# Latent attention: the copy out of PSUM on ScalarE, division and residual sum on GpSimd

## The chip, the cores and the metric

The kernel runs on one core of a Trainium2 chip. The time is the device time of one execution in microseconds (us); of several runs the median is given.

## What is computed

The reference is a two-layer perceiver over 16 sequences of 64 latents of width 256: cross-attention, latent attention, a routed feed-forward, cross-attention, a state-space mixer and a mixture of experts, each with a layer norm ahead of it and a residual sum behind it. The change lies in the latent attention of the first layer, 16 heads of width 16:

```python
scores = jnp.einsum('bhqd,bhkd->bhqk', q, k) * scale
causal = jnp.triu(jnp.full((t, t), -jnp.inf, dtype=scores.dtype), k=1)
attn = jax.nn.softmax(scores + causal, axis=-1)
ctx = jnp.einsum('bhqk,bhkd->bhqd', attn, v_c)
out = jnp.einsum('bhtd,od->bhto', ctx, W_O)
return out.transpose(0, 2, 1, 3).reshape(b, t, d)
```

and then `x = x + ...` and the layer norm of the feed-forward. The output product with W_O is joined to the value weights beforehand, so that what comes out of the mixing of values only lacks the division by the softmax's sum.

## The kernel before

The 1024 rows (16 x 64) are 8 tiles of 128, two sequences each; tile j is `xt[:, j, :]`. The kernel is written out by engine: in each block every engine has its own list of instructions, in the order of the code, and the lists meet only at semaphores. All engines enter a block after the one before has ended on all of them.

The block in question (from line 934) treats the tiles in turn. For tile j:

- TensorE: `scores` writes the masked scores of 16 heads to two of four PSUM banks (bank pair u = j % 2); `turn` transposes the exponentials (8 matmuls against the identity into banks 4 and 5); `mix` multiplies them with the values into bank 6 + u. For each pair of heads that gives 34 columns: 16 mixed values and the sum of the exponentials, twice. TensorE's order is scores of tile j+1, turn j, mix j. After the last tile it transposes the normalised rows (`norm_turn`) for the feed-forward.
- VectorE: `soft` takes the row maximum of each head (L991) and subtracts it on the way to SBUF (L994). `norm` of the tile before takes the reciprocal of the sums (L1001) and multiplies it with the mixed values (L1003), both from PSUM. Then VectorE waits for the residual sum of tile j-2 and takes that tile's layer-norm statistics (`norm_stats`, recorded as L78). Behind the loop stand the variances of the first six tiles (`norm_moments`), the division of the last tile, the statistics of the last two, and the normalisation (`norm_apply`, L95).
- ScalarE: exponential (L1024, in place in `la_sm`), and two copies of transposed exponentials from PSUM to `la_pT` (L1030). After the loop it copies the transposed rows (`norm_copies`, L111).
- GpSimd: adds the mixed values of a tile to `xt` (L941), and takes the inverse roots of the variances as a power (`norm_roots`, L91), for six tiles at once ahead of the last sum and for two behind it.

Buffers are doubled by u = j % 2: `la_sm`, `la_mx`, `la_pT`, `la_rden`, `la_av`, and the PSUM banks. The semaphores that matter: `s_av` (mixing done), `s_nm` (mixed values of a tile out of PSUM; TensorE waits for it before it mixes two tiles later into the same bank), `s_ad` (residual sum done).

Of the kernel before, what the change touches and what calls it, by code (L numbers as in the profile page):

```python
# [8 lines left out]
ALU = mybir.AluOpType  # L9
# [3 lines left out]
P = 128  # L13
B, S, D = 16, 64, 256
T = B * S
NT = T // P
# [5 lines left out]
H0, HD0 = 16, 16  # L22
NPAIR = H0 // 2
# [9 lines left out]
def bc(ap, axis, n):  # L33
    shape = list(ap.shape)
    shape.insert(axis, n)
    return ap.unsqueeze(axis).broadcast_to(shape)
def wait(eng, sem, value):
    if isinstance(value, int) and value <= 0:
        return
    eng.wait_ge(sem, value)  # L40
def perceiver(nc, a, out):
    with ExitStack() as ctx:
# [4 lines left out]
        ps = ctx.enter_context(nc.psum_tensor("ps", [P, 8, 512], F32))  # L47
# [686 lines left out]
        def latent_and_ffn(w, prep, x1, sem):  # L734
# [11 lines left out]
            def latent_attention():  # L746
# [27 lines left out]
                with nc.Block(no_gpsimd_drain=True) as block:  # L774
                    @block.sync
                    def _(sp):
                        issue(sp, WF.loads)
                        for r in range(SPARE):
                            t0, t1 = T * 8 // P + r * NT, min(T * 8 // P + r * NT + NT, MOST_TILES)
                            sp.dma_start(y_rows[t0 * P:t1 * P, :], a["x"].rearrange("b s d -> (b s) d")[0:(t1 - t0) * P, :]).then_inc(s_spare, 16)  # L780
# [140 lines left out]
                mx = own("mx", [P, 2, H0])  # L921
                pT = own("pT", [P, 2, NPAIR, P])
                rden = own("rden", [P, 2, H0])
                av = own("av", [P, 2, H0, HD0])
                s_sc = sem("la_scores_done")
                s_sb = sem("la_max_subtracted")
# [3 lines left out]
                s_av = sem("la_av_done")  # L930
# [3 lines left out]
                with nc.Block(no_gpsimd_drain=True) as block:  # L934
                    @block.gpsimd
                    def _(pool):
                        for j in range(NT):
                            if j == NT - 1:
                                norm_roots(pool, following, 0)
                            pool.wait_ge(s_nm, j + 1)  # L940
                            nc.gpsimd.tensor_tensor(xt[:, j, :], xt[:, j, :], av[:, j % 2, :, :].rearrange("p h d -> p (h d)"),  # L941
                                                    ALU.add).then_inc(s_ad, 1)
                        norm_roots(pool, following, 1)
                    @block.tensor
                    def _(pe):
                        def scores(j):
                            u = j % 2
                            wait(pe, s_sb, j - 1)
                            for h in range(DH):
                                for b in range(2):  # L950
                                    tk = slice((2 * j + b) * S, (2 * j + b + 1) * S)
                                    for r in range(2):
                                        rows = slice(64 * r, 64 * r + 64)
                                        dst = ps[64 * b:64 * b + 64, 2 * u + r, h * 4 * S:(h + 1) * 4 * S]
                                        pe.matmul(dst, identb[rows, rows], bc(causalb[rows, :], 1, 4), start=True, stop=False)
                                        mm = pe.matmul(dst, qn[rows, h, tk], kz[rows, h, :, tk], start=False, stop=True)
                            mm.then_inc(s_sc, 1)
                        def turn(j):
                            u = j % 2
                            pe.wait_ge(s_ex, j + 1)  # L960
                            for g in range(2):
                                wait(pe, s_pc, 2 * j + g - 1)
                                for i in range(4):
                                    mm = pe.transpose(ps[:, 4 + g, i * P:(i + 1) * P],
                                                      sm[:, u, g, i // 2, 2 * (i % 2):2 * (i % 2) + 2, :].rearrange("p h k -> p (h k)"), ident[:])
                                mm.then_inc(s_pt, 1)
                        def mix(j):
                            u = j % 2
                            pe.wait_ge(s_pc, 2 * j + 2)
                            wait(pe, s_nm, j - 1)  # L970
                            for g in range(2):
                                for i in range(4):
                                    hp = 4 * (i // 2) + 2 * g + i % 2
                                    for b in range(2):
                                        mm = pe.matmul(ps[64 * b:64 * b + 64, 6 + u, hp * 34:hp * 34 + 34], pT[:, u, 4 * g + i, 64 * b:64 * b + 64],
                                                       vz[:, 2 * j + b, hp, :], start=True, stop=True)
                            mm.then_inc(s_av, 1)
                        scores(0)
                        for j in range(NT):
                            if j + 1 < NT:  # L980
                                scores(j + 1)
                            turn(j)
                            mix(j)
                        norm_turn(pe, following, 0, NT)
                    @block.vector
                    def _(dve):
                        def soft(j):
                            u = j % 2
                            dve.wait_ge(s_sc, j + 1)
                            sc = ps[:, 2 * u:2 * u + 2, :].rearrange("p r (x k) -> p (r x) k", k=S)  # L990
                            nc.vector.tensor_reduce(mx[:, u, :], sc, AX, ALU.max)  # L991
                            wait(dve, s_pt, 2 * (j - 1))
                            dve.drain()
                            nc.vector.tensor_tensor(sm[:, u, :, :, :, :].rearrange("p r h e k -> p (r h e) k"), sc, bc(mx[:, u, :], 2, S),  # L994
                                                    ALU.subtract).then_inc(s_sb, 1)
                        def norm(j):
                            u = j % 2
                            dve.wait_ge(s_av, j + 1)
                            wait(dve, s_ad, j - 1)
                            o = ps[:, 6 + u, 0:NPAIR * 34].rearrange("p (x d) -> p x d", d=17)  # L1000
                            nc.vector.reciprocal(rden[:, u, :], o[:, :, 16])  # L1001
                            dve.drain()
                            nc.vector.tensor_tensor(av[:, u, :, :], o[:, :, 0:HD0], bc(rden[:, u, :], 2, HD0), ALU.mult).then_inc(s_nm, 1)  # L1003
                        for j in range(NT):
                            soft(j)
                            if j >= 1:
                                norm(j - 1)
                            if j >= 2:
                                dve.wait_ge(s_ad, j - 1)
                                norm_stats(j - 2)  # L1010
                        norm_moments(dve, following, 0, 6)
                        norm(NT - 1)
                        dve.wait_ge(s_ad, NT - 1)
                        norm_stats(NT - 2)
                        dve.wait_ge(s_ad, NT)
                        norm_moments(dve, following, 1, NT - 1)
                        norm_apply(dve, following, 0)
                        norm_apply(dve, following, 1)
                    @block.scalar
                    def _(act):  # L1020
                        for j in range(NT):
                            u = j % 2
                            act.wait_ge(s_sb, j + 1)
                            nc.scalar.activation(sm[:, u, :, :, :, :].rearrange("p r h e k -> p (r h e k)"),  # L1024
                                                 sm[:, u, :, :, :, :].rearrange("p r h e k -> p (r h e k)"), ACT.Exp,
                                                 scale=float(HD0) ** -0.5).then_inc(s_ex, 1)
                            wait(act, s_av, j - 1)
                            for g in range(2):
                                act.wait_ge(s_pt, 2 * j + g + 1)
                                nc.scalar.copy(pT[:, u, 4 * g:4 * g + 4, :],  # L1030
                                               ps[:, 4 + g, :].rearrange("p (i t) -> p i t", i=4)).then_inc(s_pc, 1)
                        norm_copies(act, following, 0, NT)
                st.close()
            def routed_ffn(first, second, joined):
# [1336 lines left out]
```

## Time and profile before

| what | us |
|---|---|
| median of 3 runs | 880.91 (877.93 to 882.81) |
| the profiled execution, its own time | 887.02 |
| its span, first to last instruction | 885.2 |
| TensorE busy in the span | 686.7 (78%) |
| VectorE busy | 443.7 (50%) |
| ScalarE busy | 245.3 (28%) |
| GpSimd busy | 254.1 (29%) |

The profile is that of one execution. PE is TensorE, DVE VectorE, ACT ScalarE, POOL GpSimd. In a time line each row gives the start in us from the span's start, the duration, the line of the kernel, the operation with the tiles that it writes and reads, and in brackets for how long the engine had been idle and what ended that. The block of the change lies between 195 and 245 us.

### The profile page before, as it was taken

The page shows a single profiled execution, that of the slowest core. Times are in us where ns is not written, and L with a number is a line of the kernel's source. Part 1 is how long each engine was busy: PE and PEld are TensorE (multiplying, and loading weights), DVE is VectorE, ACT ScalarE, POOL GpSimd, SP SyncE. Part 2 cuts the span into 40 slices and gives each one's busy share as a digit, 9 for nine tenths or more (in the row PEclk, how much of TensorE's full clock was granted, in tenths as well). Part 3 has the DMA queues.
Part 4 walks back from the last instruction along what each step waited for, and adds up shares of the span by engine and source line. Part 5 has one row for each costly group of instructions (what it writes and reads, how often), then busy time and mean ns, then how long its engine had stood idle before and what let it go on. Part 6 is the DMA issues. An engine that isn't in the chain of part 4 may idle for free. (4 is left out here: it accounts for less than half of the span.)

```text
span 885.2 us, 18944 instructions
## 1 busy us (share of the span) xinstructions
PE 686.7 (78%) x6640; PEld 472.5 (53%) x6640; DVE 443.7 (50%) x1121; ACT 245.3 (28%) x471; POOL 254.1 (29%) x289
## 2 busy tenths in 40 slices
PE   5699998977666899899899978797649889994000
PEld 4356565545534456456644467685438778882000
DVE  4333234576673643232346559857943334446923
ACT  1212121564452212121124544203322223331000
POOL 1002000201241120000000445512316445567775
PEclk9899999898776799999889955577788999997555
DMA  9999995580087779998109943001077998996334
GB/s 336 394 412 343 401 411 226 190 286 2 1 309 241 308 306 366 395 391 345 36 7 201 193 111 76 4 2 48 1 193 256 327 307 254 318 319 207 89 101 124
DMA packets 70888, 195.62 MB, mean 221 GB/s; under 512 B 11832, under 2 KB 43552, under 8 KB 65824
## 3 DMA queue, kind: packets, MB, share of 16 engines
q1 hardware_dynamic: 42688, 156.62, 50.4%
q0 software_dynamic: 6816, 18.62, 7.3%
q10 hardware_dynamic: 21312, 19.41, 6.7%
q8 instruction: 46, 0.75, 0.4%
q14 instruction: 26, 0.21, 0.1%
HBM read 181.05 MB, written 21.95 MB: 229 GB/s over the span
## 5 line engine op out<-in xcount | busy, mean ns | idle before, releaser
L2171 POOL DMA_INDIRECT moe_xg<-xn_rows,moe_idx x78 | 74.1, 950 | 81.2 <-DVE moe_idx L2073 71.4
L2181 POOL DMA_INDIRECT moe_yg<-y_rows,moe_sloti x64 | 67.9, 1061 | 19.8 <-issue 18.6
L1475 POOL TENSOR_TENSOR ss_dec<-ss_dec,ss_cT 128x256 f32<-128x256 f32 x48 | 39.7, 862 | 91.5 <-ACT ss_dec L1430 51.0
L2089 DVE TENSOR_TENSOR moe_hidT<-moe_silu,ps 128x128 f32<-128x128 f32 (+1 forms) x64 | 20.3, 317 | 78.4 <-ACT moe_silu L2141 60.1
L1288 PE MATMUL ps<-xnT,w_win 128*128 128x512 f32 x128 | 58.3, 614 | 0.0
L302 PE MATMUL ps<-x0ctxT,x0qcur 128*64 128x512 f32 (+1 forms) x256 | 46.8, 519 | 8.9 <-issue 6.7
L327 PE MATMUL ps<-x1ctxN,x1pT 128*64 128x256 f32 (+1 forms) x416 | 48.2, 390 | 6.7 <-issue 6.1
L1320 PE MATMUL ps<-ss_dec 64*64 64x32 f32 (+2 forms) x1792 | 45.6, 255 | 8.2 <-issue 5.9
L91 POOL TENSOR_TENSOR rstd<-vare,neghalf 128x2 f32<-128x2 f32 (+1 forms) x10 | 11.2, 1124 | 134.3 <-DVE vare L87 134.3
L2141 ACT ACTIVATE moe_silu<-ps 128x128 f32<-128x128 f32 (+1 forms) x64 | 19.3, 302 | 106.7 <-PE ps L2042 58.4
L327 PE MATMUL ps<-x0ctxN,x0pT 128*64 128x256 f32 (+1 forms) x416 | 46.5, 380 | 2.2 <-issue 1.6
L302 PE MATMUL ps<-x1ctxT,x1qcur 128*64 128x512 f32 (+1 forms) x256 | 46.9, 520 | 1.0 <-POOL x1qcur L568 1.0
L1320 PEld LDWEIGHTS ps<-ss_dec 64*64 64x64 f32 (+2 forms) x1792 | 39.6, 172 | 13.9 <-issue 8.0
L327 PEld LDWEIGHTS ps<-x1ctxN,x1pT 128*64 128x64 f32 (+1 forms) x416 | 32.8, 141 | 20.3 <-issue 9.4
L2125 DVE SCALAR_TENSOR_TENSOR xt<-moe_yg,moe_w,xt 128x256 f32<-128x256 f32 x64 | 26.5, 480 | 29.5 <-DMA moe_yg<-y_rows,moe_sloti 29.2
L2042 PE MATMUL ps<-moe_xgT,e_shared_gate_up_weights 128*128 128x192 f32 x224 | 41.2, 327 | 0.0
L1288 PEld LDWEIGHTS ps<-xnT,w_win 128*128 128x128 f32 x128 | 24.9, 198 | 30.2 <-issue 29.8
L2023 PE MATMUL ps<-ident,moe_xg 128*128 128x128 f32 x156 | 32.2, 289 | 10.7 <-DMA moe_xg<-xn_rows,moe_idx 10.6
L1548 DVE COPY_PREDICATED ss_gm<-w_c_lvl,ps 128x128 f32<-128x128 int32 (+1 forms) x80 | 30.8, 384 | 19.1 <-ACT ss_gm L1444 13.6
L2042 PE MATMUL ps<-moe_xgT,moe_gate_up_weights 128*128 128x128 f32 x288 | 39.5, 282 | 0.0
L327 PEld LDWEIGHTS ps<-x0ctxN,x0pT 128*64 128x64 f32 (+1 forms) x416 | 30.6, 137 | 16.3 <-issue 3.8
L302 PEld LDWEIGHTS ps<-x0ctxT,x0qcur 128*64 128x64 f32 x256 | 17.3, 140 | 39.4 <-issue 39.4
(398 smaller groups left out, 1391.0 us busy)
## 6 DMA issues: line engine op xcount, KB each, us to landing
x0ctxT<-ctx_T SPq DMA_DIRECT2D x8, 3202.0 KB, 18.9
x1ctxT<-ctx_T SPq DMA_DIRECT2D x8, 3202.0 KB, 12.8
x0ctxN<-ctx SPq DMA_DIRECT2D x8, 3072.0 KB
x1ctxN<-ctx SPq DMA_DIRECT2D x8, 3072.0 KB
y_rows<-moe_ysb ACTq DMA_DIRECT2D x78, 128.0 KB
moe_gate_up_weights<-moe_gate_up SPq DMA_DIRECT2D x36, 256.0 KB, 4.3
e_shared_gate_up_weights<-moe_gate_up SPq DMA_DIRECT2D x28, 256.0 KB, 4.6
ss_dec<-seg_rows SPq DMA_DIRECT2D x8, 768.0 KB, 17.0
```

The costliest lines, as they stand in the source:

```text
L302: mm = pe.matmul(ps[64 * b:64 * b + 64, n, 0:k1 - k0], qcur[:, u, h, 64 * b:64 * b + 64], ctxT[:, u, b, h, k0:k1], start=h == 0, stop=h == ...
L327: mm = pe.matmul(ps[64 * b:64 * b + 64, 6, 0:D], pT[0:k, u, c, 64 * b:64 * b + 64], ctxN[0:k, u, b, c, :], start=c == 0, stop=c == NC_ - 1)
L1288: mm = pe.matmul(ps[:, 2 * slot[i] + n, :], win[:, h, m * P:(m + 1) * P], xnT[:, h, n * 512:(n + 1) * 512], start=h == 0, stop=h == DH - 1)
L1320: return pe.matmul(dst, f, g, start=True, stop=True)
L1475: e.tensor_tensor(f, f, g, ALU.mult).then_inc(s, 1)
L1548: ins = nc.vector.copy_predicated(old, bc(mask, 1, 4), new)
L2023: mm = pe.transpose(ps[:, TURNED[m % 3], h * P:(h + 1) * P], xg[:, m, h * P:(h + 1) * P], ident[:])
L2042: mm = pe.matmul(ps[:, PRODUCT[place % 3], x * w:(x + 1) * w], weights[:, h, x * FE:(x + 1) * FE], xgT[:, h, col:col + w], start=h == 0, s ...
L2089: nc.vector.tensor_tensor(hidT[:, col:col + w], silu[:, col:col + w], ps[:, PRODUCT[place % 3], w:2 * w], ALU.mult).then_inc(s_hh, tiles)
L2125: ins = nc.vector.scalar_tensor_tensor(xt[:, j, :], yg[:, k, j, :], w8[:, j, k:k + 1], xt[:, j, :], ALU.mult, ALU.add)
L2171: nc.gpsimd.indirect_dma_start(out=xg[:, m, :], out_offset=None, in_=xn_rows, in_offset=bass.IndirectOffsetOnAxis(ap=idx[:, m:m + 1], axis ...
L2181: nc.gpsimd.indirect_dma_start(out=yg[:, k, j, :], out_offset=None, in_=y_rows[0:MOST_TILES * P, :], in_offset=bass.IndirectOffsetOnAxis(a ...
```

## The change

VectorE loses `norm`. ScalarE gets `keep`, which copies the 272 columns of mixed values and sums of a tile from PSUM to a new buffer `la_avs` in SBUF; it stands behind the exponential of the next tile. GpSimd takes the reciprocal of the sums as a power with exponent -1 (line 945 of the new kernel), multiplies it with the values (947) and adds to `xt` (949), with a drain between the steps. `s_nm` is now counted by ScalarE's copy, and the copy waits for the sum of tile j-2 before it writes the same half of `la_avs`.

```diff
@@ -921,6 +921,8 @@
                 mx = own("mx", [P, 2, H0])
                 pT = own("pT", [P, 2, NPAIR, P])
                 rden = own("rden", [P, 2, H0])
+                negone = own("negone", [P, H0])
+                avs = own("avs", [P, 2, NPAIR * 2, 17])
                 av = own("av", [P, 2, H0, HD0])
                 s_sc = sem("la_scores_done")
                 s_sb = sem("la_max_subtracted")
@@ -934,10 +936,16 @@
                 with nc.Block(no_gpsimd_drain=True) as block:
                     @block.gpsimd
                     def _(pool):
+                        nc.gpsimd.memset(negone[:], -1.0)
+                        pool.drain()
                         for j in range(NT):
                             if j == NT - 1:
                                 norm_roots(pool, following, 0)
                             pool.wait_ge(s_nm, j + 1)
+                            nc.gpsimd.tensor_tensor(rden[:, j % 2, :], avs[:, j % 2, :, 16], negone[:], ALU.pow)
+                            pool.drain()
+                            nc.gpsimd.tensor_tensor(av[:, j % 2, :, :], avs[:, j % 2, :, 0:HD0], bc(rden[:, j % 2, :], 2, HD0), ALU.mult)
+                            pool.drain()
                             nc.gpsimd.tensor_tensor(xt[:, j, :], xt[:, j, :], av[:, j % 2, :, :].rearrange("p h d -> p (h d)"),
                                                     ALU.add).then_inc(s_ad, 1)
                         norm_roots(pool, following, 1)
@@ -993,23 +1001,12 @@
                             dve.drain()
                             nc.vector.tensor_tensor(sm[:, u, :, :, :, :].rearrange("p r h e k -> p (r h e) k"), sc, bc(mx[:, u, :], 2, S),
                                                     ALU.subtract).then_inc(s_sb, 1)
-                        def norm(j):
-                            u = j % 2
-                            dve.wait_ge(s_av, j + 1)
-                            wait(dve, s_ad, j - 1)
-                            o = ps[:, 6 + u, 0:NPAIR * 34].rearrange("p (x d) -> p x d", d=17)
-                            nc.vector.reciprocal(rden[:, u, :], o[:, :, 16])
-                            dve.drain()
-                            nc.vector.tensor_tensor(av[:, u, :, :], o[:, :, 0:HD0], bc(rden[:, u, :], 2, HD0), ALU.mult).then_inc(s_nm, 1)
                         for j in range(NT):
                             soft(j)
-                            if j >= 1:
-                                norm(j - 1)
                             if j >= 2:
                                 dve.wait_ge(s_ad, j - 1)
                                 norm_stats(j - 2)
                         norm_moments(dve, following, 0, 6)
-                        norm(NT - 1)
                         dve.wait_ge(s_ad, NT - 1)
                         norm_stats(NT - 2)
                         dve.wait_ge(s_ad, NT)
@@ -1018,17 +1015,23 @@
                         norm_apply(dve, following, 1)
                     @block.scalar
                     def _(act):
+                        def keep(j):
+                            act.wait_ge(s_av, j + 1)
+                            wait(act, s_ad, j - 1)
+                            nc.scalar.copy(avs[:, j % 2, :, :].rearrange("p h d -> p (h d)"), ps[:, 6 + j % 2, 0:NPAIR * 34]).then_inc(s_nm, 1)
                         for j in range(NT):
                             u = j % 2
                             act.wait_ge(s_sb, j + 1)
                             nc.scalar.activation(sm[:, u, :, :, :, :].rearrange("p r h e k -> p (r h e k)"),
                                                  sm[:, u, :, :, :, :].rearrange("p r h e k -> p (r h e k)"), ACT.Exp,
                                                  scale=float(HD0) ** -0.5).then_inc(s_ex, 1)
-                            wait(act, s_av, j - 1)
+                            if j >= 1:
+                                keep(j - 1)
                             for g in range(2):
                                 act.wait_ge(s_pt, 2 * j + g + 1)
                                 nc.scalar.copy(pT[:, u, 4 * g:4 * g + 4, :],
                                                ps[:, 4 + g, :].rearrange("p (i t) -> p i t", i=4)).then_inc(s_pc, 1)
+                        keep(NT - 1)
                         norm_copies(act, following, 0, NT)
                 st.close()
             def routed_ffn(first, second, joined):
```

GpSimd's list, the whole stage, before:

```order
L941 TENSOR_TENSOR xt<-xt,la_av 128x256 x7
L91 TENSOR_TENSOR rstd<-vare,neghalf 128x6
L941 TENSOR_TENSOR xt<-xt,la_av 128x256
L91 TENSOR_TENSOR rstd<-vare,neghalf 128x2
L934 UNCONDITIONAL_BRANCH
```

and the end of it with the change, from the sixth tile on:

```order
L949 TENSOR_TENSOR xt<-xt,la_av 128x256
L945 TENSOR_TENSOR la_rden<-la_avs,la_negone 128x16
L947 TENSOR_TENSOR la_av<-la_avs,la_rden 128x256
L949 TENSOR_TENSOR xt<-xt,la_av 128x256
L91 TENSOR_TENSOR rstd<-vare,neghalf 128x6
L945 TENSOR_TENSOR la_rden<-la_avs,la_negone 128x16
L947 TENSOR_TENSOR la_av<-la_avs,la_rden 128x256
L949 TENSOR_TENSOR xt<-xt,la_av 128x256
L91 TENSOR_TENSOR rstd<-vare,neghalf 128x2
```

Each tile has three instructions in place of one, and the roots of the first six tiles still stand ahead of the last tile's.

VectorE's list at the same place, before, two tiles:

```order
L991 TENSOR_REDUCE la_mx<-ps 128x16
L994 TENSOR_TENSOR la_sm<-ps,la_mx 128x1024
L1001 RECIPROCAL la_rden<-ps 128x16
L1003 TENSOR_TENSOR la_av<-ps,la_rden 128x256
L78 BN_STATS stats<-xt 128x6
L991 TENSOR_REDUCE la_mx<-ps 128x16
L994 TENSOR_TENSOR la_sm<-ps,la_mx 128x1024
```

and with the change:

```order
L999 TENSOR_REDUCE la_mx<-ps 128x16
L1002 TENSOR_TENSOR la_sm<-ps,la_mx 128x1024
L78 BN_STATS stats<-xt 128x6
L999 TENSOR_REDUCE la_mx<-ps 128x16
L1002 TENSOR_TENSOR la_sm<-ps,la_mx 128x1024
```

The statistics, which wait for GpSimd's sum, stand directly behind the subtraction, and the next maximum behind them.

ScalarE's list, with the change:

```order
L1025 ACTIVATE la_sm<-la_sm 128x1024
L1021 COPY la_avs<-ps 128x272
L1032 COPY la_pT<-ps 128x512 x2
L1025 ACTIVATE la_sm<-la_sm 128x1024
L1021 COPY la_avs<-ps 128x272
L1032 COPY la_pT<-ps 128x512 x2
```

The copy of the tile before is new; it stands between a tile's exponential and the copies of its transposes.

## Rows read from the trace of the kernel before

**Rows 1.** The page: the span of the profiled execution.
```profile
span 885.2 us, 18944 instructions
```

**Rows 2.** Windows: stretch, its length, busy us (instructions) by engine, TensorE clock, DMA.
```profile
188.00:195.20 7.20, 3.43 (x80) 2.73 (x80) 6.79 (x16) 5.68 (x10) 0.00 (x0) 1.00 0.96 312
...
211.30:232.00 20.70, 16.77 (x324) 12.80 (x320) 17.39 (x25) 10.10 (x16) 3.64 (x5) 1.00 0.01 2
```

**Rows 3.** TensorE's time line: start, us, instruction, idle before it and its releaser.
```profile
210.28 1.13 PE L975 MATMUL ps<-la_vz,la_pT 128*64 128x34 f32 x32 [0.68 <-ACT la_pT L1030]
...
218.61 1.13 PE L975 MATMUL ps<-la_vz,la_pT 128*64 128x34 f32 x32 [0.79 <-ACT la_pT L1030]
219.67 0.32 PE L955 MATMUL ps<-la_causalb,la_identb 64*64 64x256 bf16 x4
...
220.90 1.09 PE L964 MATMUL ps<-ident,la_sm 128*128 128x128 f32 x8
222.77 1.13 PE L975 MATMUL ps<-la_vz,la_pT 128*64 128x34 f32 x32 [0.78 <-ACT la_pT L1030]
...
235.68 1.93 PE L975 MATMUL ps<-la_vz,la_pT 128*64 128x34 f32 x32 [0.68 <-ACT la_pT L1030]
```

**Rows 4.** VectorE's time line, the same stage.
```profile
216.88 1.23 DVE L991 TENSOR_REDUCE la_mx<-ps 128x16 f32<-128x1024 f32 x1 [0.17 <-PE ps L956]
218.18 1.22 DVE L994 TENSOR_TENSOR la_sm<-ps,la_mx 128x1024 f32<-128x1024 f32 x1
219.79 0.26 DVE L1001 RECIPROCAL la_rden<-ps 128x16 f32<-128x16 f32 x1 [0.38 <-PE ps L975]
220.12 0.43 DVE L1003 TENSOR_TENSOR la_av<-ps,la_rden 128x256 f32<-128x256 f32 x1
220.51 0.43 DVE L78 BATCH_NORM_STATS2 stats<-xt 128x6 f32<-128x256 f32 x1
221.05 1.22 DVE L991 TENSOR_REDUCE la_mx<-ps 128x16 f32<-128x1024 f32 x1
...
239.25 0.43 DVE L82 BATCH_NORM_STATS2 stats<-xt 128x6 f32<-128x256 f32 x1 [0.50 <-POOL xt L941]
```

**Rows 5.** GpSimd's time line, the same stage.
```profile
220.62 0.73 POOL L941 TENSOR_TENSOR xt<-xt,la_av 128x256 f32<-128x256 f32 x1 [3.43 <-DVE la_av L1003]
...
234.26 1.34 POOL L91 TENSOR_TENSOR rstd<-vare,neghalf 128x6 f32<-128x6 f32 x1 [0.44 <-DVE vare L87]
238.50 0.72 POOL L941 TENSOR_TENSOR xt<-xt,la_av 128x256 f32<-128x256 f32 x1 [2.89 <-DVE la_av L1003]
```

**Rows 6.** ScalarE's time line, the same stage.
```profile
210.66 1.06 ACT L1024 ACTIVATE la_sm<-la_sm 128x1024 f32<-128x1024 f32 x1 [0.43 <-DVE la_sm L994]
...
219.44 1.06 ACT L1024 ACTIVATE la_sm<-la_sm 128x1024 f32<-128x1024 f32 x1 [0.88 <-DVE la_sm L994]
221.65 1.07 ACT L1030 COPY la_pT<-ps 128x512 f32<-128x512 f32 x2 [1.15 <-PE ps L964]
...
241.34 3.36 ACT L111 COPY xnT<-ps 128x256 f32<-128x256 f32 x8 [5.71 <-PE ps L104]
```

**Rows 7.** GpSimd's groups by shape: count, busy us, mean ns, idle before.
```profile
L1475 POOL TENSOR_TENSOR ss_dec<-ss_dec,ss_cT 128x256 f32<-128x256 f32 x48 | 39.7, 862 | 91.5 <-ACT ss_dec L1430 51.0 <-ACT ss_dec L1440 40.5
```

**Rows 8.** GpSimd's time line: two steps, the second waiting for the first.
```profile
169.41 0.33 POOL L916 MEMSET la_vz<- 64x128 f32 x1
169.80 0.33 POOL L918 MEMSET la_vz<- 64x128 f32 x1
```

**Rows 9.** GpSimd's time line, earlier in the kernel: three powers.
```profile
17.86 1.69 POOL L91 TENSOR_TENSOR rstd<-vare,neghalf 128x6 f32<-128x6 f32 x1 [1.09 <-DVE vare L87]
...
152.13 1.33 POOL L91 TENSOR_TENSOR rstd<-vare,neghalf 128x6 f32<-128x6 f32 x1 [41.62 <-DVE vare L87]
162.82 0.69 POOL L91 TENSOR_TENSOR rstd<-vare,neghalf 128x2 f32<-128x2 f32 x1 [9.36 <-DVE vare L87]
```

**Rows 10.** VectorE's time line, beside the first of these powers.
```profile
17.68 0.69 DVE L442 TENSOR_TENSOR x0prob<-xn,x0joined_biases 128x512 f32<-128x512 f32 x1
```

## The prediction

> **What bounds the kernel now.** I read the page's span first [rows 1], to know against what the sum is made: 885.2 us on one core; the execution took 887.02 us, 1.8 us of it around the span. That execution is 6.1 us above the median of the three runs (880.91), so I add my difference to the median at the end. The change touches one stage, so I read that stage. In the table of stretches [rows 2] its steady part, 211.3 to 232.0 us, has TensorE at granted clock 1.00 (2.4 GHz) and DMA at 0.01: no transfer is involved.
>
> Then the time lines of one period. On TensorE [rows 3] the mixing of one tile starts at 218.61, the next at 222.77: 4.16 us per tile, filled with mixing, scores of the next tile, transposes, and 0.78 us of waiting for ScalarE's copies of the transposes. The reader is to see that no row of TensorE in this period waits for VectorE. VectorE [rows 4] does the opposite: its maximum waits 0.17 us for the scores, its reciprocal 0.38 us for the mixing. So TensorE with ScalarE's copies sets the pace, and VectorE's division, though it stands in the loop, costs nothing there. GpSimd [rows 5] adds for 0.73 us in each period and is otherwise idle. The end of the stage is a chain: last mixing, division, last sum (over at 238.50 + 0.72 = 239.22), statistics at 239.25 [rows 4, 5]. What follows, the routed feed-forward with its loads, is entered by all engines after this stage: DMA was at rest in it, and no earlier load runs on. I therefore pass any delay of the last sum through to the end of the kernel one to one.
>
> **The change, part by part.** *VectorE* loses eight reciprocals (0.26 us) and eight products (0.43 us) [rows 4]. In the steady part that is worth nothing, for the waits on TensorE grow instead.
>
> *ScalarE* gains one copy of 128x272 out of PSUM per tile. Eight copies of 128x256 take 3.36 us [rows 6], 0.42 each, so 0.45 by columns. It stands behind the exponential, which ends at 219.44 + 1.06 = 220.50; the next work there starts at 221.65 [rows 6]. It fits into that gap, so nothing.
>
> *GpSimd* gains, per tile, a power over 16 columns and a product over 128x256, with drains between. The product: the plain sum of that size takes 0.72 us [rows 5], the strided products in the state space 0.86 [rows 7]; its first operand has gaps and its second is spread, so I take 0.80, with these ends. A dependent step on GpSimd starts 0.06 us after the one before (169.41 + 0.33 to 169.80) [rows 8]; I take that for a drain. The power is the large unknown. With nothing beside it, it takes 0.69 us for 2 columns and 1.33 for 6 [rows 9]: 0.16 a column. Carried on to 16 columns that is 0.69 + 14 x 0.16 = 2.93 us, which I take. From below it is at least the 1.33 of 6 columns; from above, by the row of 1.69 us [rows 9], (1.69 - 0.69) / 4 = 0.25 a column, or 4.19. So one tile occupies GpSimd for T = 2.93 + 0.06 + 0.80 + 0.06 + 0.72 = **4.57 us** (2.97 to 5.83), against a period of 4.16. GpSimd becomes the slowest engine of the stage.
>
> VectorE now product 0.43 against GpSimd 0.72 to 0.86 is the first place for a rule. The Trainium skill (GPSIMD Engine Reference, Engine selection) says elementwise work with two inputs belongs on VectorE, as GpSimd is about twice as slow. By it the product would be an estimated 0.86, T 4.63 and the total about 0.5 us more than mine.
>
> *The wait that turns it into a loop.* VectorE stays in program order: behind the subtraction of tile j it waits for the sum of tile j-2 before that tile's statistics, and the maximum of tile j+1 is queued behind. So GpSimd's sum now holds VectorE, that holds the exponential, and the copy of tile j stands behind the exponential of tile j+1. From one sum to GpSimd's next start but one: statistics 0.03 after the sum [rows 4, 5], 0.43, gap to the maximum 0.11, maximum and subtraction 216.88 to 219.40, 2.52 [rows 4], 0.04 to the exponential, 1.06 [rows 6], copy 0.45, 0.07 to GpSimd [rows 4, 5]: 4.71 us. Two tiles thus take 4.71 + T, one (4.71 + 4.57) / 2 = **4.64 us**, just over GpSimd's own 4.57 + 0.03. TensorE waits for the exponential then, and gets no slower otherwise.
>
> *The sum.* The mixing of tile 1 ends at 211.41 [rows 3], but its copy waits for exponential 2, 210.66 + 1.06 = 211.72 [rows 6]; with 0.45 and 0.07 GpSimd starts tile 1 at 212.24 and ends it at 216.81. Five periods of 4.64 bring the sum of tile 6 to 240.01. The inverse roots of the first six tiles come next on GpSimd, 1.34 us [rows 5] with a gap of 0.03: 241.38. The last tile then ends at 241.38 + 0.03 + 4.57 = 245.98, against 239.22: **+6.8 us**. What is late next is the statistics of the last tile, the normalisation, the transposes and the feed-forward, each by as much. Against this execution that is 893.8; against the median **887.7 us**, or +0.8%. About 0.5% (4.4 us) is what a measurement of this kernel can tell from no change.
>
> The ends: with 1.33 us for the power, T is 2.97 and the loop (4.71 + 2.97) / 2 = 3.84, so TensorE keeps the pace. Exponential 7 ends near 219.44 + 3 x 4.16 + 1.06 = 232.98, GpSimd is through tile 6 and the roots at about 237.9, and only the last tile counts: mixing to 237.61 [rows 3], 0.05, copy 0.45, 0.07, T: 241.15, **+1.9**. With 4.19, T is 5.83, GpSimd alone sets the pace: 212.24 + 7 x 5.83 + 7 x 0.03 + 1.37 = 254.6, **+15.4**.
>
> **Rivals.** *GpSimd keeps pace (no change that can be measured).* Two points make my straight line; if wider powers are cheaper by the column, it bends. It decides at T = 4.0, a power of 2.4 us: (4.71 + 4.00) / 2 = 4.36, and the same sum gives 212.24 + 4.00 + 5 x 4.36 + 1.37 + 4.03 = 243.4, +4.2. Below that the tail alone remains, down to +1.9: 882.8 to 885.1 us. For it: only 2 and 6 columns are seen. Against: three times the columns already cost 1.9 times as much, and nothing in the two rows shows a bend.
>
> *VectorE holds up GpSimd.* The power of 6 columns takes 1.69 us where VectorE's two-input product [rows 10] runs beside it, 1.33 elsewhere: 0.36 more. If the subtraction does the same to each tile, T is 4.93, GpSimd's own pace wins, and the last sum ends at 212.24 + 7 x 4.93 + 7 x 0.03 + 1.37 = 248.3, +9.1; if the statistics do it too, T is 5.29 and it is +11.6 (890.0 to 892.5 us). Against: the subtraction takes its large operand from PSUM, and the sums beside statistics keep their 0.72 to 0.73 us. The Trainium skill (SBUF — State Buffer, SBUF: two separate sides) has a VectorE operation with two SBUF inputs lock GpSimd's reads out; the slow power agrees (1.69 against 1.33) [rows 9, 10], and a subtraction with one operand in PSUM would by that rule not count.
>
> *TensorE loses its clock.* Its waits grow from 0.78 to about 1.3 us per period. At half clock the mixing takes 1.93 instead of 1.13 us [rows 3], 1.7 times; 3.4 us of work become 5.8, a period 6.5, and five periods add 9 us to my figure: about +16, 897 us. Against: from 188.0 to 195.2 us it was busy under half the time, and the clock stayed at 1.00 [rows 2].
>
> *Faster.* Were VectorE the pace, 0.7 us less per period would give back 5 us and the tail would take 2 of it; its two waits [rows 4] speak against it.
>
> **How the numbers follow.** The forecast, between +5 and +9, gets 0.53; GpSimd keeping pace 0.22; contention 0.18; the lost clock 0.04; faster 0.03, which is mostly the scatter of the runs. Predicted is the likeliest, 887.7. The range goes from +1.6 (882.5) to +13 (894.0): it takes in the lower bound, the contention and most of the upper bound, and leaves out the clock and the last part of the dear power. Slower by over 0.5%: 0.53 + 0.18 + 0.04 = 0.75; within: 0.22; faster: 0.03.
>
> **What would show it.** In the changed profile the power over 16 columns should take near 2.9 us and the product 0.8; GpSimd should be busy almost without a gap from about 212 to 246 us; VectorE should be waiting for the sum ahead of the statistics; mixings should follow each other at 4.6 us, with TensorE waiting for the exponential ahead of the transposes, and the last sum should end near 246. It would be wrong if the power took under 2.4 us, if TensorE's period stayed at 4.16, or if the delay at the end of this stage were absorbed before the end of the kernel.

## The result and the profile after

| | median of 20 runs, us | lowest to highest |
|---|---|---|
| before | 881.04 | 874.24 to 890.01 |
| changed | 889.80 | 883.83 to 897.54 |

The ratio is 1.0104, with a 95% interval of 1.0084 to 1.0125: slower by 9.2 us (7.4 to 11.0). Predicted were +6.8 us and 887.7 us, with a range of 882.5 to 894.0. The profiled execution took 889.90 us, so it lies at the median this time:

```profile
span 888.1 us, 18956 instructions
```

GpSimd's groups by shape, in the changed kernel (count, busy us, mean ns of one, idle time before):

```profile
L945 POOL TENSOR_TENSOR la_rden<-la_avs,la_negone 128x16 f32<-128x16 f32 x8 | 23.3, 2911 | 11.2 <-ACT la_avs L1021 11.2
...
L949 POOL TENSOR_TENSOR xt<-xt,la_av 128x256 f32<-128x256 f32 x8 | 5.8, 725 | 1.1
...
L947 POOL TENSOR_TENSOR la_av<-la_avs,la_rden 128x256 f32<-128x256 f32 x8 | 5.0, 620 | 1.5 <-issue 0.5
```

The power over 16 columns takes 2.91 us, the product 0.62, the sum 0.73 as in [rows 5]. The time line of GpSimd shows them one behind the other. The first line is VectorE's first maximum, from which the stage is counted below:

```profile
196.89 1.23 DVE L999 TENSOR_REDUCE la_mx<-ps 128x16 f32<-128x1024 f32 x1 [1.75 <-PE ps L964]
...
211.38 2.91 POOL L945 TENSOR_TENSOR la_rden<-la_avs,la_negone 128x16 f32<-128x16 f32 x1 [1.21 <-ACT la_avs L1021]
214.43 0.62 POOL L947 TENSOR_TENSOR la_av<-la_avs,la_rden 128x256 f32<-128x256 f32 x1
215.20 0.72 POOL L949 TENSOR_TENSOR xt<-xt,la_av 128x256 f32<-128x256 f32 x1
215.88 2.91 POOL L945 TENSOR_TENSOR la_rden<-la_avs,la_negone 128x16 f32<-128x16 f32 x1
...
220.38 2.91 POOL L945 TENSOR_TENSOR la_rden<-la_avs,la_negone 128x16 f32<-128x16 f32 x1
...
238.09 0.72 POOL L949 TENSOR_TENSOR xt<-xt,la_av 128x256 f32<-128x256 f32 x1
238.77 1.33 POOL L91 TENSOR_TENSOR rstd<-vare,neghalf 128x6 f32<-128x6 f32 x1
240.08 2.90 POOL L945 TENSOR_TENSOR la_rden<-la_avs,la_negone 128x16 f32<-128x16 f32 x1
243.12 0.62 POOL L947 TENSOR_TENSOR la_av<-la_avs,la_rden 128x256 f32<-128x256 f32 x1
243.88 0.72 POOL L949 TENSOR_TENSOR xt<-xt,la_av 128x256 f32<-128x256 f32 x1
```

From the power of one tile to that of the next it is 4.50 us (215.88 to 220.38), without idle time. Tiles 1 to 6, then the roots of six tiles (238.77), then the last tile: its sum starts at 243.88 and ends at 244.60. In [rows 5] it started at 238.50.

VectorE, whose rows answer to [rows 4]:

```profile
215.96 0.43 DVE L78 BATCH_NORM_STATS2 stats<-xt 128x6 f32<-128x256 f32 x1 [1.93 <-POOL xt L949]
216.30 1.21 DVE L999 TENSOR_REDUCE la_mx<-ps 128x16 f32<-128x1024 f32 x1
217.58 1.23 DVE L1002 TENSOR_TENSOR la_sm<-ps,la_mx 128x1024 f32<-128x1024 f32 x1
220.46 0.43 DVE L78 BATCH_NORM_STATS2 stats<-xt 128x6 f32<-128x256 f32 x1 [1.65 <-POOL xt L949]
...
244.64 0.43 DVE L82 BATCH_NORM_STATS2 stats<-xt 128x6 f32<-128x256 f32 x1 [5.36 <-POOL xt L949]
```

The statistics (L78) wait 1.65 us for GpSimd's sum, and the next maximum stands behind them. On ScalarE ([rows 6]) the copy for GpSimd follows the exponential and takes 0.37 to 0.39 us:

```profile
218.84 1.06 ACT L1025 ACTIVATE la_sm<-la_sm 128x1024 f32<-128x1024 f32 x1 [1.62 <-DVE la_sm L1002]
219.80 0.37 ACT L1021 COPY la_avs<-ps 128x272 f32<-128x272 f32 x1
...
237.99 0.39 ACT L1021 COPY la_avs<-ps 128x272 f32<-128x272 f32 x1 [2.03 <-PE ps L983]
```

TensorE ([rows 3]) now waits for the exponential ahead of the transposes (L972), and its mixings (L983) follow each other after 4.50 us instead of 4.16:

```profile
217.27 1.13 PE L983 MATMUL ps<-la_vz,la_pT 128*64 128x34 f32 x32 [0.72 <-ACT la_pT L1032]
...
219.95 1.09 PE L972 MATMUL ps<-ident,la_sm 128*128 128x128 f32 x8 [0.33 <-ACT la_sm L1025]
221.77 1.13 PE L983 MATMUL ps<-la_vz,la_pT 128*64 128x34 f32 x32 [0.73 <-ACT la_pT L1032]
...
236.01 1.93 PE L983 MATMUL ps<-la_vz,la_pT 128*64 128x34 f32 x32 [0.68 <-ACT la_pT L1032]
```

Its clock stayed up meanwhile (the table of stretches, columns as in [rows 2], the granted clock third from the end), and GpSimd was busy for 19.1 of 20.7 us:

```profile
211.30:232.00 20.70, 15.98 (x300) 12.19 (x296) 12.85 (x14) 10.69 (x19) 19.09 (x13) 1.00 0.01 2
```

### The profile page after: what moved, and what is told of

It reads as the page before. It is cut to its first block and busy times, and to the rows that moved or that the text cites. A ratio compares the mean times of both kernels' runs of the same rounds, so it can differ in the third digit from the quotient of the medians.

```text
span 888.1 us, 18956 instructions
## 1 busy us (share of the span) xinstructions
PE 685.3 (77%) x6640; PEld 472.7 (53%) x6640; DVE 438.4 (49%) x1105; ACT 246.4 (28%) x479; POOL 278.9 (31%) x306
## 5 line engine op out<-in xcount | busy, mean ns | idle before, releaser
L2184 POOL DMA_INDIRECT moe_yg<-y_rows,moe_sloti x64 | 64.9, 1014 | 19.8 <-issue 18.9
L91 POOL TENSOR_TENSOR rstd<-vare,neghalf 128x2 f32<-128x2 f32 (+1 forms) x10 | 11.2, 1123 | 133.5 <-DVE vare L87 133.5
L327 PE MATMUL ps<-x0ctxN,x0pT 128*64 128x256 f32 (+1 forms) x416 | 46.6, 381 | 3.9 <-issue 3.3
L327 PEld LDWEIGHTS ps<-x1ctxN,x1pT 128*64 128x64 f32 (+1 forms) x416 | 32.7, 141 | 19.9 <-issue 9.0
L2026 PE MATMUL ps<-ident,moe_xg 128*128 128x128 f32 x156 | 32.5, 291 | 11.2 <-DMA moe_xg<-xn_rows,moe_idx 10.3
```

The costliest lines, as they stand in the source:

```text
L327: mm = pe.matmul(ps[64 * b:64 * b + 64, 6, 0:D], pT[0:k, u, c, 64 * b:64 * b + 64], ctxN[0:k, u, b, c, :], start=c == 0, stop=c == NC_ - 1)
L2026: mm = pe.transpose(ps[:, TURNED[m % 3], h * P:(h + 1) * P], xg[:, m, h * P:(h + 1) * P], ident[:])
L2184: nc.gpsimd.indirect_dma_start(out=yg[:, k, j, :], out_offset=None, in_=y_rows[0:MOST_TILES * P, :], in_offset=bass.IndirectOffsetOnAxis(a ...
```

## The experiments

Beside the twenty runs of the change, the runs were made in three sets (no_power, tail_spin, recip_vector and split_mix; twin, spin_early, stats_later and spin_six; the other four), and each set is compared with runs of the kernel before on the same chip. "Stage" is the time from the first maximum on VectorE to the start of the last sum on GpSimd, read in the profiled execution of each kernel; "whole" is the difference of the executions' times in us, worked out as the ratio less one, times the median of before, with its 95% interval.

| kernel | stage, us | whole, us |
|---|---|---|
| before, first profile | 40.5 | |
| twin (the kernel before again) | 38.9 | +2.3 (-0.5 to +5.1) |
| spin_early | 39.0 | -0.5 (-2.6 to +1.6) |
| the change | 47.0 | +9.2 (+7.4 to +11.0) |
| after_twin (the change again) | 46.7 | +9.7 (+4.8 to +14.5) |
| stats_later | 47.0 | +12.2 (+9.5 to +15.0) |
| no_power | 38.8 | +14.8 (+11.4 to +18.2) |
| recip_vector | 39.5 | +4.1 (+1.8 to +6.6) |
| tail_spin | 46.6 | +9.9 (+6.1 to +13.7) |
| spin_six | 55.8 | +21.7 (+18.3 to +25.2) |
| spin_twelve | 74.3 | +36.2 (+31.7 to +40.7) |
| split_mix | 36.1 | -2.4 (-5.0 to +0.3) |
| ahead | 36.8 | -1.0 (-3.9 to +1.8) |
| ahead_recip | 32.7 | -4.0 (-7.0 to -1.0) |

**Is it the power?** In no_power the reciprocal is left out of the changed kernel:

```diff
...
-                        nc.gpsimd.memset(negone[:], -1.0)
+                        nc.gpsimd.memset(rden[:], 1.0 / 32)
...
-                            nc.gpsimd.tensor_tensor(rden[:, j % 2, :], avs[:, j % 2, :, 16], negone[:], ALU.pow)
-                            pool.drain()
```

> Leaves out the reciprocal of the softmax sums: a constant 1/32 stands in its place, set once; the copy by ScalarE, the product, the sum and their drains stay. If GpSimd's own length per tile (4.50 us in the changed trace, of which the power is 2.91 and its gap 0.14) sets the pace, GpSimd needs 1.45 us per tile, TensorE goes back to 4.16 us per tile, and the last sum comes about 0.5 us later than in the kernel before: +0 to +1 us on the whole. If part of the loss lies outside this stage or in the copy by ScalarE (the 20 runs lost about 9 us, the stage about 5.4 to 6.3), about +3 us stay.

```profile
196.70 1.23 DVE L996 TENSOR_REDUCE la_mx<-ps 128x16 f32<-128x1024 f32 x1 [1.75 <-PE ps L961]
...
235.49 0.72 POOL L946 TENSOR_TENSOR xt<-xt,la_av 128x256 f32<-128x256 f32 x1
```

The stage is at 38.8 us, as in twin: with the power everything that the stage had lost is gone. The whole says nothing of that. Other values reach the experts, the routing comes out differently, and the number of tiles there is taken from the data: GpSimd makes 84 gathers of rows for the experts,

```profile
L2171 POOL DMA_INDIRECT moe_xg<-xn_rows,moe_idx x84 | 79.6, 948 | 87.7 <-DVE moe_idx L2073 75.3 <-issue 12.4
```

against 78 in the changed kernel:

```profile
L2174 POOL DMA_INDIRECT moe_xg<-xn_rows,moe_idx x78 | 73.8, 946 | 82.0 <-DVE moe_idx L2076 72.5 <-issue 9.6
```

With a data-dependent stage behind the edit, the whole can't be timed with wrong numbers in it. So the same was asked with the division kept, by recip_vector: VectorE takes the reciprocal from ScalarE's copy, a tile later, and GpSimd multiplies and adds.

```diff
...
-                            pool.wait_ge(s_nm, j + 1)
-                            nc.gpsimd.tensor_tensor(rden[:, j % 2, :], avs[:, j % 2, :, 16], negone[:], ALU.pow)
-                            pool.drain()
+                            pool.wait_ge(s_dn, j + 1)
...
+                        def denom(j):
+                            dve.wait_ge(s_nm, j + 1)
+                            nc.vector.reciprocal(rden[:, j % 2, :], avs[:, j % 2, :, 16]).then_inc(s_dn, 1)
...
                             if j >= 2:
-                                dve.wait_ge(s_ad, j - 1)
-                                norm_stats(j - 2)
-                        norm_moments(dve, following, 0, 6)
+                                denom(j - 2)
+                            if j >= 3:
+                                dve.wait_ge(s_ad, j - 2)
+                                norm_stats(j - 3)
+                        denom(NT - 2)
+                        dve.wait_ge(s_ad, 6)
+                        norm_moments(dve, following, 0, 5)
+                        denom(NT - 1)
...
```

> The changed kernel with the reciprocal back on VectorE, from ScalarE's copy in SBUF, one tile later, and the statistics one tile later still; GpSimd keeps product and sum. GpSimd needs 1.45 us per tile. By the theory of GpSimd's pace: TensorE at 4.16 us per tile, last sum about 0.7 us later than before, +0 to +1.5 us. If ScalarE's copy or VectorE's waits for it hold the loop, TensorE's period is above 4.3 us and the whole +2 us or more.

The stage is 39.5 us, 0.6 above twin, and TensorE's mixings are 4.10 us apart. Ahead of the last sum GpSimd pauses for 0.53 us, where such a gap is 0.15 elsewhere (last section); that is 0.4 of the 0.6:

```profile
217.13 1.13 PE L979 MATMUL ps<-la_vz,la_pT 128*64 128x34 f32 x32 [0.73 <-ACT la_pT L1036]
...
221.23 1.13 PE L979 MATMUL ps<-la_vz,la_pT 128*64 128x34 f32 x32 [0.72 <-ACT la_pT L1036]
...
236.32 0.72 POOL L945 TENSOR_TENSOR xt<-xt,la_av 128x256 f32<-128x256 f32 x1 [0.53 <-issue]
```

So the copy on ScalarE and the product on GpSimd cost next to nothing in the stage; the power was its loss. The whole, +4.1 us, is above the 1.5 us that were expected at most; its interval begins at 1.8. For the whole it is therefore not shown that all of the loss goes with the power. The surplus isn't in the stage; more on it below.

**GpSimd alone, or the loop over VectorE?** The prediction took the statistics' wait for a loop with 4.64 us a tile. stats_later takes that wait out of the way of the maximum:

```diff
-                            if j >= 2:
-                                dve.wait_ge(s_ad, j - 1)
-                                norm_stats(j - 2)
-                        norm_moments(dve, following, 0, 6)
+                            if j >= 3:
+                                dve.wait_ge(s_ad, j - 2)
+                                norm_stats(j - 3)
+                        dve.wait_ge(s_ad, 6)
+                        norm_moments(dve, following, 0, 5)
```

> The changed kernel; VectorE takes the statistics of a tile one tile later, so that its wait for GpSimd's sum no longer stands ahead of the next maximum. If GpSimd alone sets the pace (4.50 us per tile in the changed trace), VectorE and TensorE run ahead, GpSimd stays at 4.50 and the last sum comes as in the changed kernel: within 1 us of it, +8 to +10 us against the kernel before. If the loop over VectorE, ScalarE and GpSimd holds the pace, as the prediction had it, the sums come closer together and 1 to 2 us come back.

TensorE is back at 4.10 us a tile and done with the last mixing at 234.95:

```profile
217.70 1.13 PE L983 MATMUL ps<-la_vz,la_pT 128*64 128x34 f32 x32 [0.73 <-ACT la_pT L1033]
...
221.80 1.13 PE L983 MATMUL ps<-la_vz,la_pT 128*64 128x34 f32 x32 [0.73 <-ACT la_pT L1033]
...
233.82 1.13 PE L983 MATMUL ps<-la_vz,la_pT 128*64 128x34 f32 x32 [0.73 <-ACT la_pT L1033]
```

GpSimd isn't helped by it. Its powers stay 4.50 us apart, and the last sum starts 47.0 us after the first maximum, as before this edit:

```profile
216.31 2.91 POOL L945 TENSOR_TENSOR la_rden<-la_avs,la_negone 128x16 f32<-128x16 f32 x1
...
220.81 2.91 POOL L945 TENSOR_TENSOR la_rden<-la_avs,la_negone 128x16 f32<-128x16 f32 x1
...
244.31 0.72 POOL L949 TENSOR_TENSOR xt<-xt,la_av 128x256 f32<-128x256 f32 x1
```

The wait on VectorE slows VectorE and TensorE, but the end of the stage is GpSimd's alone. That the loop sets the pace, as the prediction had it, is refuted. The whole, +12.2 us, lies above the 8 to 10 us that were expected, with an interval from 9.5.

**Does a delay at the end of the stage pass through one to one?** tail_spin is the kernel before with three powers of 16 columns, whose result nobody reads, ahead of the last sum; spin_six has six, spin_twelve twelve, and spin_early has the three at the start of the block, where GpSimd idles.

```diff
...
                             if j == NT - 1:
                                 norm_roots(pool, following, 0)
+                                for _ in range(3):
+                                    pool.drain()
+                                    nc.gpsimd.tensor_tensor(spun[:], fours[:], neghalf[:, 0:H0], ALU.pow)
```

> The kernel before, with three powers of 16 columns on GpSimd, into a buffer that nobody reads, between the inverse roots of the first six tiles and the last sum. Steady part unchanged. Three times 2.91 us and 0.14 us of gap are 9.2 us; the roots end at 235.6, so the last sum would end near 245.5 instead of 239.2, +6.3 us. If a delay of the last sum passes through one to one: +6.3 us on the whole. If later stages make more of it: +8 to +9. If they absorb some: under +4.

spin_early:

```diff
                     def _(pool):
+                        nc.gpsimd.memset(fours[:], 4.0)
+                        for _ in range(3):
+                            pool.drain()
+                            nc.gpsimd.tensor_tensor(spun[:], fours[:], neghalf[:, 0:H0], ALU.pow)
                         for j in range(NT):
```

> The kernel before, with the three powers of tail_spin at the start of the block, where GpSimd waits for 10 us anyway (9.2 us of work). Same instructions as tail_spin, none of them on the path. If only the delay of the last sum costs time: 0, within 2 us. If GpSimd's longer list of instructions itself costs what tail_spin, recip_vector and the changed kernel lost beyond their stage: about +3 us.

> As tail_spin, with six powers: the last sum another 9.0 us later, 15 us later than in the kernel before. One to one: +15 us, so 9 us above tail_spin. If later stages make more of a delay, by the factor that tail_spin showed (9.9 for 6.3): +23. If tail_spin's surplus is an offset: +18.

> As tail_spin, with twelve powers: the last sum 18 us later than in spin_six, 33 to 35 us later than in the kernel before. One to one with at most the 2 us that the unchanged kernel showed against itself: +33 to +37. If later stages make 1.4 times as much of every delay, as tail_spin and spin_six could be read: +46.

GpSimd's time line in tail_spin has the three powers between roots and sum:

```profile
233.66 1.34 POOL L91 TENSOR_TENSOR rstd<-vare,neghalf 128x6 f32<-128x6 f32 x1 [0.43 <-DVE vare L87]
235.16 8.98 POOL L945 TENSOR_TENSOR la_spun<-la_fours,neghalf 128x16 f32<-128x16 f32 x3 [0.17 <-issue]
244.11 0.72 POOL L947 TENSOR_TENSOR xt<-xt,la_av 128x256 f32<-128x256 f32 x1
```

Stages longer than twin's by 7.6, 16.9 and 35.4 us gave wholes longer by 9.9, 21.7 and 36.2. The largest delay decides: at 1.4 times it would have been +46 or more, and its interval ends at 40.7. So a delay passes through about one to one. spin_six taken alone would not say so: its interval begins at 18.3, above the 16.9 of its stage. spin_early, with the same instructions off the path, costs nothing (-0.5), so the longer list on GpSimd is no cost in itself.

What is left is a surplus of 1 to 5 us in the whole over the stage, in the three spins, in recip_vector, in stats_later and in the change; twin, where nothing is changed, shows +2.3, within its interval of nothing, in the set that stats_later and spin_six belong to. The profiled executions show how far the part behind the stage scatters. From the start of the last sum to the end of the span it takes 646.7 us in the first profile of before and 640.2 in twin, the same kernel, and 644.2 in the change, 646.1 in recip_vector, 639.4 in spin_six and 639.5 in spin_twelve. One kernel thus differs there by 6.5 us from one execution to another, more than any surplus. A small cost behind the stage is not excluded by that, but no trace shows one.

> The kernel before, nothing changed: what one kernel against itself gives here, and a second profiled execution of it. Any theory: 0, within the interval. Its profiled execution should be near the median of 881 us, and show where the 887 us of the first one were lost.

> The changed kernel, nothing altered, beside the others on one chip. Any theory: +7 to +11 us against the kernel before; its profiled execution should have the stage from the first maximum to the last sum at 47 us again, with GpSimd at 4.50 us per tile.

**What the first profile of before hid.** twin took 879.55 us under the profiler, the first execution 887.02. Part of it is in this very stage: 38.9 against 40.5 us. The table of stretches, kernel before, first execution, over the end of the stage:

```profile
232.00:237.60 5.60, 4.11 (x48) 3.46 (x44) 1.70 (x10) 2.16 (x3) 2.06 (x2) 0.59 0.01 3
```

and twin:

```profile
232.00:237.60 5.60, 3.00 (x68) 2.54 (x64) 3.03 (x14) 2.13 (x3) 2.19 (x3) 1.00 0.01 3
```

In the first the clock had fallen to 0.59 in the mean, in twin it was 1.00 (2.4 GHz). So the last transposes took 1.97 us in the first,

```profile
233.04 1.97 PE L964 MATMUL ps<-ident,la_sm 128*128 128x128 f32 x8 [0.82 <-ACT la_sm L1024]
```

and the last mixing 1.93 [rows 3]; in twin they took 1.09 and 1.13:

```profile
233.61 1.09 PE L964 MATMUL ps<-ident,la_sm 128*128 128x128 f32 x8 [0.82 <-ACT la_sm L1024]
235.48 1.13 PE L975 MATMUL ps<-la_vz,la_pT 128*64 128x34 f32 x32 [0.78 <-ACT la_pT L1030]
```

Why the clock fell in one of the two the traces don't show: TensorE had waited 0.82 us for the exponential ahead of these transposes in both. It is no rare case. In the six executions of kernels that are alike up to the last tile (before, twin and the four spins) the last mixing took 1.13 us once, 1.40 to 1.43 three times and 1.93 twice, in before and in spin_six. Twin's first maximum and its last sum:

```profile
198.56 1.22 DVE L991 TENSOR_REDUCE la_mx<-ps 128x16 f32<-128x1024 f32 x1 [1.75 <-PE ps L956]
...
237.49 0.72 POOL L941 TENSOR_TENSOR xt<-xt,la_av 128x256 f32<-128x256 f32 x1 [1.31 <-DVE la_av L1003]
```

In the changed kernel the last mixing took 1.93 us, too, but nobody waits for it: it is over at 237.94, its copy at 238.38, and GpSimd takes up the last tile only at 240.08.

**A version that beats both.** If TensorE's wait for ScalarE's copies was the pace of the kernel before, it can be shortened or filled. split_mix waits for each copy ahead of its half of the mixing:

```diff
-                            pe.wait_ge(s_pc, 2 * j + 2)
                             wait(pe, s_nm, j - 1)
                             for g in range(2):
+                                pe.wait_ge(s_pc, 2 * j + g + 1)
```

> The kernel before, where the mixing of a tile waits for ScalarE's first copy ahead of its first half and for the second copy ahead of its second half, instead of both ahead of both. If TensorE with the wait for the copies (0.78 us per tile) sets the pace, as the prediction reads it, about 0.5 us per tile come back: period near 3.7, -3 to -4 us on the whole. If VectorE were the pace (its waits of 0.17 and 0.38 us used up), the period stays at 4.1 or above and the whole within 1 us.

The mixings follow each other after 3.80 us in the mean (215.69 to 234.68 in five), near the 3.7 that were expected, for TensorE still waits 0.39 us for the first copy. The stage is 2.8 us shorter than twin's; the whole, -2.4 us, is just short of clear. ahead fills the wait with the scores of a later tile:

```diff
                         scores(0)
+                        scores(1)
                         for j in range(NT):
-                            if j + 1 < NT:
-                                scores(j + 1)
                             turn(j)
+                            if j + 2 < NT:
+                                scores(j + 2)
                             mix(j)
```

> The kernel before, with TensorE's scores two tiles ahead: transposes of tile j, scores of tile j+2, mixing of tile j, so that ScalarE's copies run under the scores. If TensorE with its wait for the copies sets the pace, that wait (0.78 us) goes and VectorE, with about 3.6 us of work per tile, becomes the pace: 0.5 us less per tile, -3.5 to -4.5 us on the whole. If VectorE's order (it waits for the mixing between two tiles) holds the loop, the period stays near 4 us: within 1 us.

The rival was right here: the whole moved by -1.0 us only, though the stage of the profiled execution is 2.2 us shorter than twin's. VectorE's reciprocal waits for the mixing (0.88 us at 220.10), and two tiles take 8.1 us (215.65 to 223.79):

```profile
215.65 0.26 DVE L1002 RECIPROCAL la_rden<-ps 128x16 f32<-128x16 f32 x1
...
220.10 0.26 DVE L1002 RECIPROCAL la_rden<-ps 128x16 f32<-128x16 f32 x1 [0.88 <-PE ps L975]
...
223.79 0.26 DVE L1002 RECIPROCAL la_rden<-ps 128x16 f32<-128x16 f32 x1 [0.18 <-PE ps L975]
...
231.13 1.93 PE L975 MATMUL ps<-la_vz,la_pT 128*64 128x34 f32 x32 [0.68 <-ACT la_pT L1031]
```

That is 4.07 us a tile, hardly less than 4.16. What this execution gains it has gained at the start: its second sum starts 11.2 us after the first maximum, twin's 14.3 us. And its last two mixings took 1.93 us each, at a granted clock of 0.72 from 222.0 to 232.0 us, so its stage of 36.8 us has a loss of clock in it; whether the other executions had it too is not on record.

ahead_recip does the same to recip_vector, where VectorE doesn't wait for the mixing:

> recip_vector (copy on ScalarE, reciprocal on VectorE, product and sum on GpSimd) with the scores two tiles ahead. VectorE has some 3.1 us of work per tile, GpSimd 1.45, TensorE 3.4: TensorE sets the pace. By the theory that the power alone was dear, and not the division of labour: period near 3.5, 0.6 us less per tile than before, the tail 0.5 us longer: -4 to -5 us. If the copy on ScalarE or the longer chain of handovers is what costs: no faster than ahead, and above -2 us.

TensorE goes from mixing (L979) to the next transposes (L968) without a wait, 3.31 us a tile:

```profile
214.73 1.13 PE L979 MATMUL ps<-la_vz,la_pT 128*64 128x34 f32 x32
215.79 1.09 PE L968 MATMUL ps<-ident,la_sm 128*128 128x128 f32 x8
...
218.04 1.13 PE L979 MATMUL ps<-la_vz,la_pT 128*64 128x34 f32 x32
```

The stage is 32.7 us, 6.2 less than twin's, and the whole -4.0 us (-7.0 to -1.0), the only one of these versions whose interval lies below nothing; it is faster than the kernel before and, by more, than the changed one. It keeps the change's copy on ScalarE and product on GpSimd, and only has the reciprocal back on VectorE.

## Why the prediction was right, and where it was off

**The pace.** That GpSimd becomes the slowest engine was right, for the reason given. The power carried on from 2 and 6 columns was put at 2.93 us and took 2.91 in all eight tiles. The product took 0.62 us, not the 0.80 between two rows, less even than the plain sum; a step behind a drain started 0.14 us after the end of the one before (214.29 to 214.43), not 0.06. These errors nearly cancel: 4.50 us a tile for 4.57. The row of 0.69 us that the line started from [rows 9] was not one "with nothing beside it": VectorE worked on a tile from PSUM from 162.65 on. The line held all the same.

**The loop.** The step "VectorE's wait turns it into a loop of 4.64 us" failed. The terms were right in kind, but 4.71 us was too long: the maximum starts 0.34 us after the statistics (215.96 to 216.30), where 0.54 had been summed from rows in which it waited; the copy starts 0.10 before the exponential's noted end and takes 0.37, not 0.45. From the sum's end at 215.92 to the copy's at 220.17 and the 0.07 to GpSimd it is 4.32 us, so the loop would take (4.32 + 4.50) / 2 = 4.41, less than GpSimd's own 4.50. stats_later confirmed it.

**The sum.** From the first maximum at 198.04 the prediction had the last sum start at 245.26, 47.2 us; it took 47.0 and 46.7. That this is so close is luck in part: GpSimd began tile 1 after 14.5 us instead of 14.2, the six tiles took 27.4 us instead of 27.8, and even that only with a pause of 0.4 us that nobody had foreseen, and from there to the last sum it was 5.1 us instead of 5.25. What was off is the other side, the sum at 239.22: it came from an execution in which the clock had fallen ahead of the last tile. With twin's 38.9 us the difference is 47.0 - 38.9 = 8.1, not 6.8, and that is within the interval of the whole; spin_early, whose stage is that of before as well, took 39.0.

**The tail.** That any delay of the last sum passes through was right, by spin_twelve. The roots ahead of the last tile took 1.33 us of the path, as put.

**The rivals.** By the number alone, +9.2 us lies just past the forecast's +5 to +9 and next to the +9.1 of contention; the rows tell the two apart. GpSimd keeping pace fell with the 2.91 us. Contention did not show: all eight powers and products took the same time beside VectorE's subtractions (2.90 to 2.92 and 0.62 us). The rule of the Trainium skill (SBUF — State Buffer, SBUF: two separate sides) agrees with that: it has the SBUF port that GpSimd shares with VectorE locked by VectorE operations in a two-port mode or with two SBUF inputs, and the subtraction has one operand in PSUM. The clock stayed at 1.00 in the steady part, although TensorE waited longer. The rule of the Trainium skill (GPSIMD Engine Reference, Engine selection) that elementwise work with two inputs is about twice as slow on GpSimd would have put the product at an estimated 0.86; 0.62 against the 0.43 of VectorE's product, which read from PSUM, is 1.4 times here, and the dear step was the power. By the prediction's own sum 0.86 would have added 0.3 us to the total, not 0.5.

## What to carry to other kernels

Before work is moved to an idle engine, add up what one round of the loop costs there, per instruction and by its own rows; an engine that is 29% busy over the kernel can still become the slowest of one stage, and a power in place of a reciprocal is the step to look at. Read a stage's baseline from more than one execution, for one whose clock happened to fall there hides part of a loss. And a wait that is taken off one engine counts only as far as the next engine allows: stats_later stopped at GpSimd, ahead at VectorE's order.

## What was not expected

GpSimd's power cost 0.16 us a column here, in a straight line from 2 to 16 columns (0.69, 1.33, 2.91; but the two columns at the end of this stage took 0.92 us in both kernels, where VectorE's normalisation runs beside them), while a product over 256 columns, one operand with gaps and one spread, took 0.62, less than the plain sum of 256 columns (0.73). One of the eight tiles took 4.89 us instead of 4.50 in the changed kernel, in after_twin and stats_later too: its product started 0.53 us after the power instead of 0.14, with nothing that the profile shows it waiting for. The same 0.53 us stands once in spin_twelve between two of its powers, which read and write the same buffers as the others, so it isn't the product or its buffers; what it is stays open.

```profile
256.56 15.06 POOL L945 TENSOR_TENSOR la_spun<-la_fours,neghalf 128x16 f32<-128x16 f32 x5 [0.53 <-issue]
```
